# Largest values over partitions: from GpSimd to TensorE and VectorE, with another order of first loads, clearing and weight splits

**Trace summary.** One profiled execution on the slowest core, in us unless ns is written; L12 is line 12 of the kernel. 1 busy time (PEld: TensorE's weight loads), 2 busy tenths in 40 slices (PEclk: granted clock), 3 DMA queues, 4 the chain that ended last, 5 costly groups with the idle time before them and its releaser, 6 DMA issues.

```text
span 950.5 us, 13703 instructions
## 1 busy us (share of the span) xinstructions
PE 812.3 (85%) x3840; PEld 367.8 (39%) x3840; DVE 583.6 (61%) x1162; ACT 507.1 (53%) x1545; POOL 326.9 (34%) x367
## 2 busy tenths in 40 slices
PE   6585041389998999899999999899989998998898
PEld 4231010144443444344444444444434443443343
DVE  4762556567765686567566756775667665765231
ACT  1375273348923893379417941894179516961230
POOL 2043124314432444235333434343424432461130
PEclk9798575599998999989999999999989998999899
DMA  7492726342564345524643454445434553442101
GB/s 248 94 358 53 204 56 134 58 109 45 92 142 115 74 77 136 112 77 80 139 105 92 77 126 109 103 77 124 115 87 88 104 130 99 83 84 70 31 1 45
DMA packets 236439, 98.74 MB, mean 104 GB/s; under 512 B 213384, under 2 KB 219128, under 8 KB 236280
## 3 DMA queue, kind: packets, MB, share of 16 engines
q1 hardware_dynamic: 236264, 97.11, 43.5%
q10 hardware_dynamic: 144, 1.26, 0.3%
HBM read 36.46 MB, written 11.54 MB: 50 GB/s over the span
## 4 chain that ended last, share of the span: by engine, by line
PE 59%; DVE 12%; issue 10%; DMA 7%; POOL 5%; SPq 4%; ACT 2%; DVEq 0%; POOLq 0%; ACTq 0%
PE big L1170 40%; PE big L1323 14%; PE sc L1170 4%; SPq L365 3%; DVE xn L905 3%; DMA xt<-xn 2%; DMA x<-in_x 2%; DVE amax L792 2%; POOL x L546 2%; DVE stats L882 2%; DVE xa L894 1%; PE aux L1256 1%; DMA stage_a<-in_wg_t 1%; DMA xa<-in_x 1%; POOL rstd L514 1%
## 5 line engine op out<-in xcount | busy, mean ns | idle before, releaser
L532 POOL TENSOR_TENSOR stage_a<-stage_b,stage_a 128x512 f16<-128x512 f32 x96 | 111.1, 1157 | 301.7 <-ACT stage_a L684 301.7
L1170 PE MATMUL big<-xt,wg_hi 128*128 128x512 f16 x768 | 191.4, 395 | 15.2 <-DMA xt<-xn 12.9
L1170 PE MATMUL big<-xt,wu_hi 128*128 128x512 f16 x768 | 186.1, 386 | 0.5 <-issue 0.5
L651 ACT ACTIVATE prob<-prob,nmax 128x77 f32<-128x77 f32 x512 | 176.0, 349 | 5.1 <-DVE nmax L951 5.1
L1323 PE MATMUL big<-wd_hi,stage_a 128*128 128x512 f16 x768 | 169.5, 379 | 0.0
L972 DVE SCALAR_TENSOR_TENSOR stage_b<-stage_b,big 128x512 f32<-128x512 f32 x96 | 65.8, 685 | 114.8 <-ACT stage_b L677 114.8
L1170 PEld LDWEIGHTS big<-xt,wg_hi 128*128 128x128 f16 x768 | 76.4, 100 | 104.3 <-issue 28.1
L1170 PEld LDWEIGHTS big<-xt,wu_hi 128*128 128x128 f16 x768 | 75.4, 100 | 99.1 <-issue 15.7
L1323 PEld LDWEIGHTS big<-wd_hi,stage_a 128*128 128x128 f16 x768 | 74.1, 98 | 93.1 <-issue 5.5
L661 ACT ACTIVATE p<-prob 128x616 f16<-128x616 f32 x128 | 91.1, 715 | 34.7 <-POOL prob L520 31.4
L633 ACT ACTIVATE xn<-xa 128x512 f16<-128x512 f32 x60 | 35.2, 625 | 129.1 <-DVE xa L899 125.7
(11 more groups left out here) (124 smaller groups left out, 989.5 us busy)
## 6 DMA issues: line engine op xcount, KB each, us to landing
xa<-in_x SPq DMA_DIRECT2D x9, 1024.0 KB, 5.0
out<-x SPq DMA_DIRECT2D x28, 256.0 KB, 2.3
x<-in_x SPq DMA_DIRECT2D x24, 256.0 KB, 2.7
stage_a<-in_wg_t SPq DMA_DIRECT2D x1, 3072.0 KB, 12.0
stage_b<-in_wu_t SPq DMA_DIRECT2D x1, 3072.0 KB, 22.5
stage_a<-in_wd_t SPq DMA_DIRECT2D x1, 3072.0 KB, 11.4
wd_lo<-in_ctx_t SPq DMA_DIRECT2D x2, 616.0 KB, 7.3
cap<-in_mask SPq DMA_DIRECT2D x8, 154.0 KB, 2.2
```

Source lines behind the costliest of these rows:

```text
L532: pool.tensor_tensor(h_lo[:, m, :], hf[:, m % 2, :], h_hi[:, m, :], ALU.subtract).then_inc(h_lo_done, 1)
L651: ins = act.activation(cols, cols, ACT.Exp, bias=nmax[:, c % 2, t, j:j + 1], accum_out=psums[:, c % 2, t, j:j + 1])
L1170: mm = pe.matmul(bank, lhs, rhs, start=(n == 0), stop=(n == len(pairs) - 1))
```

**Starting point.**

| what | value |
| --- | --- |
| median of 3 runs | 957.41 us (957.08 to 959.67) |
| the profiled execution's own time | 952.32 us |
| span of its trace | 950.5 us |
| TensorE busy | 812.3 us (85%) |
| VectorE busy | 583.6 us (61%) |
| ScalarE busy | 507.1 us (53%) |
| GpSimd busy | 326.9 us (34%) |

**Task.**

```python
# x (8, 512, 512), context (8, 77, 512), 16 heads of 32, hidden 1536
def attention(query, key, value, mask, Wq, bq, Wk, bk, Wv, bv, Wo, bo):
    q = split_heads(query @ Wq + bq)
    k = split_heads(key @ Wk + bk)
    v = split_heads(value @ Wv + bv)
    scores = einsum('bhqd,bhkd->bhqk', q, k) / sqrt(32)
    scores = where(mask == 0, -1e9, scores)
    attn = einsum('bhqk,bhkd->bhqd', softmax(scores), v)
    return merge_heads(attn) @ Wo + bo

def ffn(x, w_gate, w_up, w_down):      # weights are int32, scaled by 1/127
    h = silu(x @ wg.T) * (x @ wu.T)
    return h @ wd.T

x = x + tanh(g_xattn) * attention(layernorm(x), ctx, ctx, mask, ...)
x = x + tanh(g_ffn) * ffn(layernorm(x), w_gate, w_up, w_down)
```

**Patch.** The reduction over partitions moves: TensorE multiplies the column of partial maxima, broadcast to 128 columns, with the identity, so that each partition holds all 128 values in a row of PSUM (`across`), and VectorE reduces that row (`global_largest`). There are six groups: the key weight, context, both biases and the query weight together; then the value, gate, up, output and down weights alone. GpSimd clears the low tiles in halves and in other slots. The down weight is split in slots 12 and 13 instead of after the slots. The first x and the query weight are loaded before the value bias and the gates, and the tanh of the gates comes after the first queries.

```diff
-WQ, WV, WO, CX, WG, WU, WD, WK, VB, QB, KB = range(11)
+WK, CX, QB, KB, WQ, WV, WG, WU, WD, WO, VB = range(11)
 HI_ORDER = [WQ, WG, WU, WO, WD]
 SCALE_ORDER = [WQ, QB, KB, VB, WG, WU, WO, WD]
-AMAX_ORDER = [WK, CX, WQ, WV, WG, WU, WO, WD]
...
+GROUPS = [(WK, WQ + 1), (WV, WV + 1), (WG, WG + 1), (WU, WU + 1), (WO, WO + 1), (WD, WD + 1)]
+GROUP_OF = {WQ: 0, WV: 1, WG: 2, WU: 3, WO: 4, WD: 5}
+READY = [5, 6, 7, 8, 9, 10]
...
 SCALE_STEPS = {4: [WU], 5: [WO], 12: [WD]}
-SPLIT_STEPS = {1: [(WG, 2)], 2: [(WG, 3)], 4: [(WU, 0)], 5: [(WU, 1), (WU, 2)], 6: [(WU, 3)], 7: [(WO, 0)]}
+SPLIT_STEPS = {1: [(WG, 2)], 2: [(WG, 3)], 4: [(WU, 0)], 5: [(WU, 1), (WU, 2)], 6: [(WU, 3)], 7: [(WO, 0)],
+               12: [(WD, 0), (WD, 1)], 13: [(WD, 2), (WD, 3)]}
+CLEAR_STEPS = {0: [(0, 0), (0, 1)], 4: [(1, 0)], 6: [(1, 1)], 9: [(2, 0)], 10: [(2, 1)]}
 LOW_STEPS = {3: [WG], 7: [WU], 8: [WO]}
...
+        def across_bank(g):
...
+            if g < 2:
+                return sc[:, :, :].rearrange("p t (n s) -> p (t n) s", s=P)
+            return big[2][:, :].rearrange("p (n s) -> p n s", s=P)
...
             for dst, src in ((bq_sb, bq), (bk_sb, bk)):
-                sp.dma_start(dst[:, :], src).then_inc(small_loaded, 16)
+                sp.dma_start(dst[:, :], src).then_inc(bias_loaded, 16)
+            load_x(0)
+            sp.dma_start(pt_sb[:, :, :], wq.rearrange("(k p) n -> p k n", p=P)).then_inc(wq_loaded, 16)
             sp.dma_start(bv_sb[:, :], bv.partition_broadcast(P)).then_inc(small_loaded, 16)
             sp.dma_start(gates[:, 1:2], g_ffn.partition_broadcast(P)).then_inc(small_loaded, 16)
-            load_x(0)
-            sp.dma_start(pt_sb[:, :, :], wq.rearrange("(k p) n -> p k n", p=P)).then_inc(wq_loaded, 16)
             sp.dma_start(wv_sb, wv.rearrange("(k p) n -> p k n", p=P)).then_inc(wv_loaded, 16)
...
-            def largest_of_all(n):
-                pool.wait_ge(amax_done, AMAX_ORDER.index(n) + 1)
-                if n == WD:
-                    pool.partition_all_reduce(gmax_q[:, :], amax_q[:, :], P,
-                                              bass.bass_isa.ReduceOp.max).then_inc(gmax_done, 1)
-                else:
-                    pool.partition_all_reduce(gmax[:, n:n + 1], amax[:, n:n + 1], P,
-                                              bass.bass_isa.ReduceOp.max).then_inc(gmax_done, 1)
+            def clear(n, half):
+                lo = (wg_lo, wu_lo, wd_lo)[n]
+                count = lo.shape[1] // 2
+                pool.memset(lo[:, count * half:count * (half + 1), :], 0.0).then_inc(lo_cleared, 1)
...
                             low_values(V_STEPS[s])
-                        for n, quarter in LARGEST_STEPS.get(s, []):
-                            if n != WD or quarter == 3:
-                                largest_of_all(n)
-                        if s == max(V_STEPS) + 1:
-                            pool.wait_ge(v_done, B)
-                            pool.memset(wd_lo[:, :, :], 0.0).then_inc(lo_cleared, 1)
+                        for n, half in CLEAR_STEPS.get(s, []):
+                            if n == 0 and half == 0:
+                                pool.wait_ge(k_first, 1)
+                                pool.wait_ge(k_stored, 16)
+                            if n == 2 and half == 0:
+                                pool.wait_ge(v_done, B)
+                            clear(n, half)
                         if s == SLOTS // 2 + 2:
...
-            largest_of_all(WK)
-            largest_of_all(CX)
-            pool.wait_ge(b_amax_done, 1)
-            pool.partition_all_reduce(gmax_b[:, :], amax_b[:, :], P, bass.bass_isa.ReduceOp.max).then_inc(b_gmax_done, 1)
             layernorm_scale1(0)
-            for n in (WQ, WV, WG):
-                largest_of_all(n)
-            pool.wait_ge(k_first, 1)
-            pool.wait_ge(k_stored, 16)
-            pool.memset(wg_lo[:, :, :], 0.0).then_inc(lo_cleared, 1)
-            pool.memset(wu_lo[:, :, :], 0.0).then_inc(lo_cleared, 1)
             low_values(0)
...
                         for n, quarter in SPLIT_STEPS.get(s, []):
+                            if n == WD and quarter == 0:
+                                act.wait_ge(v_done, B)
                             split_in_parts(n, quarter)
-                if isinstance(b, int) and b == 0:
-                    act.wait_ge(v_done, B)
-                    for quarter in range(4):
-                        split_in_parts(WD, quarter)
                 high_layernorm(1, b)
...
-            act.wait_ge(small_loaded, 80)
-            act.activation(tgate[:, :], gates[:, :], ACT.Tanh).then_inc(tgate_done, 1)
+            act.wait_ge(bias_loaded, 32)
             for half in (0, 1):
                     copy_keys(c, half)
-                if half == 0:
-                    split_weights(WQ, wq_hi[:, :, :], pt_sb[:, :, :])
+            split_weights(WQ, wq_hi[:, :, :], pt_sb[:, :, :])
             high_layernorm(0, 0)
...
             front(0)
+            act.wait_ge(small_loaded, 48)
+            act.activation(tgate[:, :], gates[:, :], ACT.Tanh).then_inc(tgate_done, 1)
             high_values(0)
...
+            def global_largest(g):
+                first, end = GROUPS[g]
+                dve.wait_ge(across_done, g + 1)
+                dve.tensor_reduce(gmax[:, first:end], across_bank(g)[:, 0:end - first, :], AX.X,
+                                  ALU.max).then_inc(gmax_done, 1)
+                dve.wait_ge(gmax_done, g + 1)
             def weight_scales(n):
-                dve.wait_ge(gmax_done, AMAX_ORDER.index(n) + 1)
-                if n == WD:
-                    dve.tensor_reduce(gmax[:, n:n + 1], gmax_q[:, :], AX.X, ALU.max).then_inc(gmax_done, 1)
-                    dve.wait_ge(gmax_done, len(AMAX_ORDER) + 1)
+                global_largest(GROUP_OF[n])
                 scales(n, gmax[:, n:n + 1])
...
+                dve.wait_ge(small_loaded, 48)
                 dve.tensor_reduce(v_bound[:, 0:1], bv_sb[:, :], AX.X, ALU.max,
                                   apply_absolute_value=True).then_inc(bound_done, 1)
-                dve.wait_ge(gmax_done, AMAX_ORDER.index(WV) + 1)
+                global_largest(GROUP_OF[WV])
                 dve.scalar_tensor_tensor(v_bound[:, 1:2], gmax[:, WV:WV + 1], float(D), gmax[:, CX:CX + 1],
...
-                dve.wait_ge(b_gmax_done, 1)
-                dve.wait_ge(gmax_done, AMAX_ORDER.index(WQ) + 1)
-                dve.scalar_tensor_tensor(qk_bound[:, 0:1], gmax[:, WQ:WQ + 1], float(D), gmax_b[:, 0:1],
+                dve.scalar_tensor_tensor(qk_bound[:, 0:1], gmax[:, WQ:WQ + 1], float(D), gmax[:, QB:QB + 1],
                                          ALU.mult, ALU.add).then_inc(qk_scaling, 1)
...
                 dve.wait_ge(qk_scaling, 2)
-                dve.tensor_tensor(qk_bound[:, 2:3], qk_bound[:, 1:2], gmax_b[:, 1:2], ALU.add).then_inc(qk_scaling, 1)
+                dve.tensor_tensor(qk_bound[:, 2:3], qk_bound[:, 1:2], gmax[:, KB:KB + 1], ALU.add).then_inc(qk_scaling, 1)
                 scales(QB, qk_bound[:, 0:1])
...
                 dve.wait_ge(flags_done, f + 1)
-                dve.wait_ge(lo_cleared, f + 1)
+                dve.wait_ge(lo_cleared, 2 * f + 2)
                 beyond = dve.value_load(flags[0:1, f:f + 1], min_val=0, max_val=1)
...
                     dve.wait_ge(wd_loaded, 16)
-                    ins = dve.tensor_reduce(amax_q[:, quarter:quarter + 1], stage_a[:, HID * quarter:HID * (quarter + 1)],
-                                            AX.X, ALU.max, apply_absolute_value=True)
+                    dve.tensor_reduce(amax_q[:, quarter:quarter + 1], stage_a[:, HID * quarter:HID * (quarter + 1)],
+                                      AX.X, ALU.max, apply_absolute_value=True).then_inc(amax_q_done, 1)
                     if quarter == 3:
-                        ins.then_inc(amax_done, 1)
+                        dve.wait_ge(amax_q_done, 4)
+                        dve.tensor_reduce(amax[:, n:n + 1], amax_q[:, :], AX.X, ALU.max).then_inc(amax_done, 1)
...
             largest(CX, ctx_sb.rearrange("p k n -> p (k n)"))
-            dve.wait_ge(small_loaded, 80)
-            for n, bias in enumerate((bq_sb, bk_sb)):
-                ins = dve.tensor_reduce(amax_b[:, n:n + 1], bias[:, :], AX.X, ALU.max, apply_absolute_value=True)
-            ins.then_inc(b_amax_done, 1)
+            dve.wait_ge(bias_loaded, 32)
+            for n, bias in ((QB, bq_sb), (KB, bk_sb)):
+                largest(n, bias[:, :])
             moments1(0)
             largest(WQ, pt_sb[:, :, :].rearrange("p k n -> p (k n)"))
+            weight_scales(WQ)
             apply_layernorm1(0)
-            weight_scales(WQ)
             query_key_scales()
...
+            def across(g):
+                first, end = GROUPS[g]
+                pe.wait_ge(amax_done, READY[g])
+                if g > 0:
+                    pe.wait_ge(gmax_done, g)
+                if g == 2:
+                    pe.wait_ge(q_copied, 1)
```

(32 more changed lines are left out.)

**Outcome.** New time over old: 0.9707, so faster.

| | before | after |
| --- | --- | --- |
| median of 4 runs each | 957.25 us (951.45 to 959.67) | 927.42 us (925.77 to 929.67) |
| span of the trace | 950.5 us | 925.0 us |
| projection of batch 0 begins | 183.82 us | 160.99 us |
| from there to the end of the span | 766.7 us | 764.0 us |

The change makes the kernel faster: ratio 0.9707, 95% interval 0.9669 to 0.9745. Of the 25.5 us between the two spans, 22.8 us are gained before the projection of batch 0.

What follows compares the result with a forecast made beforehand. The first 184 us were taken as bound by a chain through VectorE, ScalarE and GpSimd, TensorE bounding the rest; some 35 us of GpSimd's turns saved, 11 given back, 24 net: 933.5 us, range 925 to 943.

Steps and rivals of the forecast that it cites:

- The prediction's way to the other side: GpSimd's gaps belong to its ordinary operations and stay, only 8 us of TensorE's order added: 966 us; slower given 0.02.
- 8 lost: Up to the first values: gate weight's scan slides back about 7 us, very first step loses about 1 us.
- 12.7 gained: Ahead of the first value remainder: VectorE's 12.73 us stop, put down to GpSimd's turn and clearing, goes.
- 3.5 gained: GpSimd's gap behind the second weight's reduction: its removal gives about 3.5 us.
- 5.8 gained: VectorE's 5.82 us wait at 118.85, the output weight's scale, goes whole.
- 2.7 gained: GpSimd's 7.01 us gap behind the reduction at 118.44: about 2.7 us count, as ScalarE is busy until 123.8.
- new waits: Waits on value stores and product round trips: some 3 us lost.
- TensorE's order: Value weight's product stands behind four query chunks: VectorE loses about 12 us, 5 to 6 idle before; gate scan about 7 later.
- the very first step: Products queue behind the keys, ending near 27.7, and the layernorm moves behind the scale: about 1 us lost, none gained.
- The last turns: GpSimd's two gaps around the reduction at 161.41, 13.3 us together: about 10.5 us count as gain.

Runs made afterwards that it cites:

- the second time: No edit: the kernel after timed again on one chip with the run of the reductions alone; 920.38 us (ratio 0.9689) against 953.62 us before.

**Why the prediction was right, and where its terms were off.**

**The main cause.** In the kernel before, GpSimd stood idle for 6.0 to 7.6 us eight times where it turned between ordinary operations and a reduction over partitions (and 11.14 us ahead of its first reduction), and a good part of this lay on the chain of the first batch. Shown two ways by where the projection of batch 0 begins, which ends the part of the kernel that was changed. With the reductions alone moved to TensorE and VectorE, all orders as before, the projection of batch 0 began at 157.7 us instead of 183.8 (915.0 against 952.1 us in all). With three reductions put back on GpSimd that nobody waits for, it began at 181.8 instead of 161.0 us, with 7.64 us of idle time behind the first and 6.20, 6.96, 6.23 and 6.84 us on both sides of the last two: 33.9 us, of which 20.9 reached the projection. Ahead of the first of the three no such idle time shows: GpSimd had been waiting for VectorE there for 10.27 us. The prediction's way to the other side, that these idle times belong to GpSimd's ordinary operations and stay, did not come: in the kernel after none is left that shows no cause, but for 0.2 us at the very start. The Trainium skill (GPSIMD Engine Reference, 2.1 Instruction dispatch) says that the first call to freshly loaded code on GpSimd pays about 6 us that no instruction in the profile shows. The idle times here, 5.99 to 7.60 us in the kernel before, are of that size, but they come back at later turns and on the way back too, and no run shows what GpSimd does in them.

**The sum.** The prediction was 933.5 us: about 35 us of GpSimd's idle time saved, 11 us given back, so 24 us less than before, all of it in the first batch. Measured were 927.42 us, 29.8 us less than before, within the range of 925 to 943. The first batch gave 22.8 us by the traces. How far the kernel after is ahead at the same operation, before minus after:

| operation | before | after | ahead | what the prediction had for the stretch |
| --- | --- | --- | --- | --- |
| first values copied | 62.88 | 69.83 | -6.95 | 8 lost |
| third values copied | 80.45 | 78.77 | +1.68 | 12.7 gained |
| fifth values copied | 103.08 | 103.14 | -0.06 | nothing |
| low probabilities behind the up weight's scan, end | 113.03 | 107.75 | +5.3 | 3.5 gained |
| output weight's scale | 118.85 | 107.98 | +10.9 | 5.8 gained |
| low probabilities behind the output weight's scale, start | 127.31 | 115.08 | +12.2 | 2.7 gained |
| projection | 183.82 | 160.99 | +22.8 | 10.5 gained |

The last column adds up to 27.2 us; the 3 us foreseen for new waits had no place of their own, so 24.2 us stand against the 22.8 measured. That the two are so near is in part luck, as the steps below missed both ways.

**TensorE's order, right.** That the product for the value weight would stand behind the query chunks and hold VectorE up was foreseen with 7 us. VectorE stopped for 13.63 us, the scan of the gate weight (the pass that takes its largest value per partition) began at 61.18 instead of 54.55 us, 6.6 us later. With that product moved ahead of the chunks the projection began 8.2 us earlier, at 152.8 us, a little more than the 7 us foreseen. For the very first step the prediction had 1 us lost: the query weight's low part began at 33.65 against 33.90 us, a quarter of a microsecond gained.

**New waits, too small.** The prediction allowed 3 us for value stores and product round trips. The round trips are short (0.80 us of product, 0.28 us of reduction), but TensorE works in order: the product for a weight waits for its scan, and the values of the next slot wait behind it. VectorE stood idle for value products in five waits, 10.3 us in all. So of the 12.7 us for which VectorE had waited for GpSimd ahead of the third values only 8.6 came through, and 1.7 us went again by the fifth values, against nothing foreseen there. Part of this is TensorE's clock, which the prediction left out: its first product of values behind the gate weight's maximum took 6.14 us at a granted clock of 0.58, after idle times of 3.29 and 5.32 us, and 3.66 us at 1.00 in the kernel before; VectorE waited 2.26 us for it. With the product for the value weight moved ahead of the chunks it took 3.60 us and that wait was gone. The larger gain behind the up weight's reduction (5.3 for 3.5 us) made up part of it; of the 2.7 us foreseen behind the output weight's scale only 1.4 came.

**The last turns, right.** Of GpSimd's 13.3 us of idle time around the last reduction 10.5 were to count, as the down weight's split now stands among the last probabilities; 10.6 us did.

**The new orders, overrated.** The prediction let the shift of clearing and splits ride along with the gain. With only the orders new and the reductions still on GpSimd, the projection began 3.4 us earlier than before; but on top of the reductions they cost 3.3 us (157.7 to 161.0), and 4.8 us in the medians of a common chip (915.55 and 920.38 us). Read from the traces, not tried alone: about 1 us of it is the 3.04 us split of the down weight, which now stands ahead of the last pair of probabilities, and 2.3 us stand already at the value weight's maximum (57.52 us against 55.26 us with the reductions alone). With the reductions alone VectorE applies the first layernorm ahead of the query weight's scale, and the query chunks begin 1.2 us earlier. The first values run on TensorE until 3.57 us before them, where in the kernel after TensorE stands idle for 12.58 us. In the kernel after the first four pairs of query matmuls then take 1.01 to 1.06 us each, at a granted clock of 0.50 (1.2 GHz); with the reductions alone the first two take 0.59 us at 1.00 (2.4 GHz), and only the next two 1.06 us.

**What is left.** The medians differ by 7 us more than the first batches. The prediction said that the loop is unchanged. What the loop takes is not steady, though: the same kernel took 764.0 us behind the projection at a granted clock of 0.97 the first time and 753.8 us at 0.99 the second, and the kernel before spread over 8 us in its own four runs (951.45 to 959.67), and its profiled execution, 952.32 us, was a quick one. The pair differed by 33.2 us the second time (953.62 and 920.38 us). Whether the change also brings the loop a better clock is open: the kernel before has a trace of the first time only. Against it speaks that with the reductions still on GpSimd and only the orders new one execution had the loop at 0.99 as well (752.5 us).

**What to carry to other kernels.**

Idle time of GpSimd called "issue" at the changes between a reduction over partitions and an ordinary operation is a price per turn, paid even when nobody needs the result; group such reductions (three behind one another paid once here, see below; grouping alone was not tried), or do them with a small product and a row reduction on engines already running. When work moves to TensorE, look at what stands before and behind it in TensorE's order, and at whether it leaves TensorE idle and then at the lower clock: one product of 0.38 us in the wrong place cost 8.2 us here. The Trainium skill (GPSIMD Engine Reference, 4.1 Engine selection) names GpSimd for reductions along partitions; for maxima of one to five columns the measurement decided the other way.

**What was not expected of the hardware.**

The turn back is not paid by a clearing. In the run with three unused reductions the clearing at 114.29 us follows its reduction without a gap, and the 6.96 us come only before the next TENSOR_TENSOR. Reductions behind one another do not pay either; in the kernel before, the timeline of GpSimd shows

```profile
15.20 0.72 POOL L555 PARTITION_ALL_REDUCE gmax<-amax  x2 [11.14 <-issue]
15.82 0.44 POOL L593 PARTITION_ALL_REDUCE gmax_b<-amax_b  x1
...
61.20 0.72 POOL L555 PARTITION_ALL_REDUCE gmax<-amax  x1 [16.11 <-DVE amax L792]
61.96 5.22 POOL L600 MEMSET wg_lo<- 128x6144 f16 x1
```

At 15.20 and 15.82 three reductions follow one another with one idle time ahead of them, and at 61.96 a clearing stands right behind a reduction.
